# A graph layer's first stage with every block transposed by VectorE, fed by DMAs of 32 partitions

## The chip, the cores and the metric

The kernel runs on one core of a Trainium2 chip. The metric is the device time of one execution in microseconds (us). The kernel before was timed three times: median 2711.16 us, lowest 2710.58, highest 2712.56. All inputs and the output lie in HBM.

## The reference

`x` and `h` are 8192 x 128, `adj` is 8192 x 8192, all fp32. `adj` has few entries that are not zero, and is treated as dense.

```python
x1 = layernorm(x + 0.9 * (adj @ x) + 0.1 * h)                 # first stage
H  = x1 @ W.T + b;  s = H @ a_s;  r = H @ a_r                 # heads
e  = leaky_relu(adj * s + adj * r.T, 0.2)
att = softmax(where(adj > 0, e, -9e15), axis=1)
out = layernorm(x1 + att @ H)                                 # second stage
```

`adj` has 256 MiB and is read twice: once for `adj @ x`, once for the attention.

## The kernel before

The first stage walks over 16 groups of 512 rows of `adj`. For a group it forms `(adj @ x)` transposed, 128 features by 512 rows, as a sum over 64 blocks of 128 columns of `adj`. TensorE contracts over partitions, so each block of 512 rows x 128 columns has to be transposed first. It is then split in two fp32r parts, `ah` (rounded, by ScalarE, L370 and L373) and `al` (the rest, by VectorE, L456), and three matmuls of 512 columns each are summed in one PSUM bank: xh with ah, xl with ah, xh with al (L561 to L563).

Blocks are of two kinds, in a fixed alternation:

- T, 36 of the 64: a DMA of 128 partitions brings 1 MB in pieces of 2 KB (L298). TensorE transposes four squares of 128 x 128 into PSUM (L549).
- V, 28 of the 64: four DMAs of 32 partitions bring 256 KB each in pieces of 512 B (L303), for the partitions 0 to 31, 32 to 63, 64 to 95, 96 to 127 in this order. They place the four quarters of the columns so that VectorE's transpose of 32 x 32 squares (L447) gives the wanted block. The row order of `x` is permuted to fit (L280).

SP's queue sends all loads of `adj` and of `x`'s pieces, in an order written out by hand (`loads`). The ring `a_ring` has four slots of 1 MB, two for each kind, and a slot's next load waits until its blocks are transposed. GpSimd's queue sends the loads of the group's rows of `x` and `h` and the store of x1 (L325, L326, L338), and GpSimd works out four small factors per group (L330 to L336). The work on the group before (move, mix, turn, add, statistics, norm, heads, and r spread over the partitions into `r_wide`, L595 and L395) is placed at fixed steps between the blocks of the next group.

The second stage (L697 to L839) walks over 64 tiles of 128 rows. It loads chunks of 128 x 2048 of `adj` (8 KB pieces), forms the logits on ScalarE and VectorE (L191, L199), masks (L748), takes the exponentials (L713), transposes on TensorE (L815), copies out of PSUM (L705, L765) and multiplies by `Haug` in fp32 (L827). Of each fp32 matmul the trace shows two instructions: 4096 calls at L827 are 8192 of them. ScalarE's first two chunks of logits (`EARLY`) are worked out at the end of the first stage.

Of the kernel before, what the change touches and what calls it, by code (L numbers as in the profile page):

```python
# [38 lines left out]
def gnn_kernel(nc, x, adj, h, W, b, a_s, a_r, out):  # L39
# [8 lines left out]
    JW = 512  # L48
    LOADS = N // JW
    BPL = JW // P  # L50
    RING = 4
    TB = 5
    TURN_BANKS = 4
    LAG = 4

    V_LOADS = 7 * LOADS // 16
    T_LOADS = LOADS - V_LOADS
    V_BLOCKS, T_BLOCKS = V_LOADS * BPL, T_LOADS * BPL
    kinds = ["V" if ((k + 1) * V_BLOCKS + NB // 2) // NB > (k * V_BLOCKS + NB // 2) // NB else "T" for k in range(NB)]
    nth = [kinds[:k].count(kinds[k]) for k in range(NB)]  # L60
    step_of = {kind: [k for k in range(NB) if kinds[k] == kind] for kind in "TV"}
    x_block = [nth[k] + (T_BLOCKS if kinds[k] == "V" else 0) for k in range(NB)]
    load_order = sorted(((kind, c) for kind, loads in (("T", T_LOADS), ("V", V_LOADS)) for c in range(loads)),
                        key=lambda load: step_of[load[0]][load[1] * BPL])
    VLEAD = 2
    XBEFORE = 5
    XPIECE = JW
    XBLOCKS = XPIECE // P
    XPIECES = N // XPIECE
    first_step = [min(k for k in range(NB) if x_block[k] // XBLOCKS == i) for i in range(XPIECES)]  # L70
    piece_order = sorted(range(XPIECES), key=lambda i: first_step[i])
    Q = 32
    assert GROUPS % 2 == 0
# [18 lines left out]
    adj_groups = adj.rearrange("(g a p) j -> g p a j", a=SUB, p=P)  # L92
# [3 lines left out]
    x_squares = x.rearrange("(l q s r) f -> l q r s f", q=P // Q, s=JW // P, r=Q)  # L96
# [6 lines left out]
    with ExitStack() as ctx:  # L103
# [14 lines left out]
        r_wide = sb("r_wide", [P, N])  # L118
        Haug = sb("Haug", [P, NB, HC])
        a_ring = sb("a_ring", [P, RING * SUB * JW])  # L120

        square_slot = a_ring[:, :].rearrange("p (s m w) -> p s m w", s=RING, m=BANK // Q)


        with ExitStack() as place:
            xh = sb("xh", [P, N], F32R, place)
        t = [sb("t0", [P, N])]
        high = sb("high", [P, 2, CHUNKS])
        load_slot = a_ring[:, :].rearrange("p (s a j) -> p s a j", s=RING, a=SUB)
        chunk_slot = a_ring[:, 0:RING * CW].rearrange("p (s j) -> p s j", s=RING)  # L130

        x_raw = Haug[:, :, :].rearrange("p b c -> p (b c)")[:, 0:N]

        const_in = sem("const_in")
        x_in = [sem(f"x_in{i}") for i in range(XPIECES)]
# [3 lines left out]
        chunk_in = [sem(f"chunk_in{i}") for i in range(RING)]  # L139
# [5 lines left out]
        turned = sem("turned")  # L145
# [4 lines left out]
        prod_moved = sem("prod_moved")  # L150
        prod_turned = sem("prod_turned")
# [15 lines left out]
        r_moved = sem("r_moved")  # L167
# [38 lines left out]
        with L0:  # L206
# [5 lines left out]
            xl = sb("xl", [P, N], F32R, L0)  # L212
            ah = sb("ah", [P, TB, BANK], F32R, L0)
            al = sb("al", [P, TB, BANK], F32R, L0)
            vt = sb("vt", [P, 2, BANK], F32, L0)
# [3 lines left out]
            prod = sb("prod", [P, BANK], F32, L0)  # L219
# [3 lines left out]
            sr = sb("sr", [P, SUB, 2], F32, L0)  # L223
# [7 lines left out]
            PROD, M0, M1, M2 = range(TURN_BANKS, TURN_BANKS + 4)  # L231
# [4 lines left out]
            at = {name: k * NB // 64 for name, k in dict(  # L236
                move=2, mix=3, turn=5, add=7, stats=9, means=11, norm=16, x1t=20, x1tm=21, heads=24, headm=26,
                rturn=30, rmove=31).items()}

            def buf(k):  # L240
                return k % TB

            def slot_of(kind, c, odd):

                return (odd * (V_LOADS if kind == "V" else T_LOADS) + c) % 2 + (2 if kind == "V" else 0)

            def slot_loads(kind, c, g, odd):

                per_group = V_LOADS if kind == "V" else T_LOADS
                pairs = g // 2 if isinstance(g, int) else (g - odd) // 2  # L250
                return pairs * per_group + (odd * per_group + c) // 2 + 1

            def groups(eng, group):

                group(0, None, 0)
                for g in range(1, GROUPS):
                    group(g, g - 1, g % 2)

            WEIGHTS_AT = NB // 4
# [4 lines left out]
            def _(sp):  # L264
                xv = x.rearrange("(b p) f -> p b f", p=P)

# [6 lines left out]
                def x_piece(i):  # L273

                    to = x_raw[:, i * XPIECE:(i + 1) * XPIECE].rearrange("p (b f) -> p b f", f=F)
                    if i * XBLOCKS < T_BLOCKS:
                        sp.dma_start(to, xv[:, i * XBLOCKS:(i + 1) * XBLOCKS, :]).then_inc(x_in[i], 16)
                    else:
                        for q in range(P // Q):
                            sp.dma_start(to[q * Q:(q + 1) * Q], x_squares[i, q]).then_inc(x_in[i], 16)  # L280

                def loads(g, before, odd):
                    met = []
                    for kind, c in load_order:
                        first = step_of[kind][c * BPL]
                        if isinstance(g, int) and g == 0:
                            for i in piece_order:
                                if i not in met and first_step[i] <= first:
                                    x_piece(i)
                                    met.append(i)  # L290
                            if len(met) == 3:
                                weights()
                                met.append("weights")
                        slot = slot_of(kind, c, odd)
                        if kind == "T":

                            wait(sp, turned, (g * T_LOADS + c - 1) * BPL)
                            sp.dma_start(load_slot[:, slot], adj_groups[g, :, :, c * JW:(c + 1) * JW])\  # L298
                                .then_inc(slot_in[slot], 16)
                        else:  # L300
                            wait(sp, v_turned, (g * V_LOADS + c - 1) * BPL)
                            for q in range(P // Q):
                                sp.dma_start(square_slot[q * Q:(q + 1) * Q, slot], adj_squares[g, T_LOADS + c, q])\  # L303
                                    .then_inc(slot_in[slot], 16)
                groups(sp, loads)

                for c in range(RING):
                    if c < 2:
                        sp.wait_ge(turned, (GROUPS * T_LOADS - 1 + c) * BPL)
                    else:  # L310
                        sp.wait_ge(v_turned, (GROUPS * V_LOADS - 1 + c - 2) * BPL)
# [37 lines left out]
            def _(act):  # L349
# [5 lines left out]
                for i in piece_order[:2]:  # L355
                    x_hi(i)
# [505 lines left out]
```

## Time and profile before

| | |
|---|---|
| median of 3 runs | 2711.16 us |
| profiled execution | 2711.25 us, span 2709.5 us |
| PE busy | 2468.8 us (91%) |
| VectorE busy | 2271.9 us (84%) |
| ScalarE busy | 2034.3 us (75%) |
| GpSimd busy | 572.2 us (21%) |
| DMA | 565.06 MB, mean 209 GB/s |

The profile page has a strip of 40 slices (67.7 us each) with the busy share of each engine in tenths; slices 1 to 19 are the first stage, 21 to 40 the second. A busy share is no distance from the end: which wait ends last in each stage has to be read from the views below. The time outside the span is 1.75 us.

### The profile page before, as it was taken

How to read it: one execution, taken by the hardware profiler on the slowest of the kernel's cores; microseconds unless marked ns; L12 is line 12 of the kernel's file. 1: busy time of each engine (PE TensorE's matmuls, PEld its weight loads, DVE VectorE, ACT ScalarE, POOL GpSimd, SP SyncE). 2: the span in 40 equal slices, each digit the busy share in tenths (PEclk: the TensorE clock that was granted, in tenths of full speed). 3: DMA queues.
4: the chain of work that ended last, by engine and by line, in shares of the span. 5: the costliest groups of instructions: out<-in, count | busy, mean ns of one | idle time of the engine just before them, and what ended most of it. 6: DMA issues, size and time to landing. Idle time of an engine off the chain costs nothing.

```text
span 2709.5 us, 45243 instructions
## 1 busy us (share of the span) xinstructions
PE 2468.8 (91%) x17989; PEld 2246.7 (83%) x17989; DVE 2271.9 (84%) x2885; ACT 2034.3 (75%) x2115; POOL 572.2 (21%) x439
## 2 busy tenths in 40 slices
PE   5888888888888888888699999999999999999998
PEld 4666676667666766767599999999999999999998
DVE  5777787777877777767799999999999999999995
ACT  4554554555545554545799999999999999999996
POOL 0000000000000000000033333333333343333343
PEclk9999999999999999999799999999999999999999
DMA  9999999999999999999455555555555555555551
GB/s 219 236 231 219 225 233 230 203 231 225 237 219 214 224 220 228 215 207 223 177 193 195 211 213 207 202 193 194 198 213 211 209 197 193 194 202 212 210 209 71
DMA packets 366946, 565.06 MB, mean 209 GB/s; under 512 B 17424, under 2 KB 255120, under 8 KB 333968
## 3 DMA queue, kind: packets, MB, share of 16 engines
q1 hardware_dynamic: 358800, 541.19, 74.5%
q0 software_dynamic: 7936, 20.98, 2.6%
q8 instruction: 142, 2.33, 0.4%
q14 instruction: 68, 0.56, 0.1%
HBM read 553.72 MB, written 8.39 MB: 207 GB/s over the span
## 4 chain that ended last, share of the span: by engine, by line
PE 51%; DVE 0%; POOL 0%; ACT 0%; issue 0%; DVEq 0%; POOLq 0%; ACTq 0%
PE ps L827 34%; PE ps L815 17%; DVE t L748 0%; DVE t L199 0%; ACT t L713 0%; ACT t L191 0%; POOL o L690 0%; POOL out_x L693 0%; POOL rstd L686 0%; POOL ve L682 0%; DVE y L778 0%; DVE st L781 0%; DVE mv L783 0%; DVE rden L773 0%; DVE high L199 0%
## 5 line engine op out<-in xcount | busy, mean ns | idle before, releaser
L827 PE MATMUL ps<-Haug,pt 128*128 128x129 f32 x8192 | 1007.4, 275 | 0.0
L827 PEld LDWEIGHTS ps<-Haug,pt 128*128 128x128 f32 x8192 | 955.9, 191 | 6.6
L705 ACT COPY pt<-ps 128x1024 f32<-128x1024 f32 x448 | 688.1, 1536 | 9.2 <-PE ps L815 9.2
L713 ACT ACTIVATE t<-t,shift_bias 128x2048 f32<-128x2048 f32 x256 | 650.9, 2543 | 3.8 <-DVE t L748 3.8
L191 ACT ACTIVATE t<-r_wide,leak_cols 128x2048 f32<-128x2048 f32 x256 | 651.3, 2546 | 1.1 <-PEq L206 1.1
L748 DVE SCALAR_TENSOR_TENSOR t<-a_ring,t 128x2048 f32<-128x2048 f32 x256 | 578.2, 2285 | 0.0
L370 ACT CAST ah<-ps 128x512 fp32r<-128x512 f32 x576 | 335.7, 585 | 318.9 <-PE ps L549 298.0
L561 PE MATMUL ps<-ah,xh 128*128 128x512 f32 x1024 | 473.0, 462 | 109.8 <-DVE al L456 109.4
L815 PE MATMUL ps<-ident,t 128*128 128x128 f32 x4096 | 535.8, 274 | 15.2 <-ACT t L713 15.2
L373 ACT CAST ah<-vt 128x512 fp32r<-128x512 f32 x448 | 278.1, 621 | 288.9 <-DVE vt L447 256.0
L199 DVE CUSTOM_DVE_ANT_0 t<-a_ring,t,high 128x2048 f32<-128x2048 f32 x192 | 451.8, 2353 | 48.9 <-DVE high L199 37.6
L447 DVE STREAM_TRANSPOSE vt<-a_ring 128x512 f32<-128x512 f32 x448 | 314.8, 703 | 204.2 <-DMA a_ring<-in_adj 204.0
L815 PEld LDWEIGHTS ps<-ident,t 128*128 128x128 f32 x4096 | 461.8, 141 | 18.0 <-ACT t L713 15.6
L456 DVE TENSOR_TENSOR al<-ps,ah 128x512 fp32r<-128x512 f32 x576 | 388.0, 680 | 90.8 <-ACT ah L370 89.1
L549 PE MATMUL ps<-ident,a_ring 128*128 128x128 f32 x2304 | 366.3, 284 | 96.4 <-DMA a_ring<-in_adj 96.4
L549 PEld LDWEIGHTS ps<-ident,a_ring 128*128 128x128 f32 x2304 | 295.1, 146 | 190.6 <-DMA a_ring<-in_adj 115.7
L562 PE MATMUL ps<-ah,xl 128*128 128x512 f32 x1024 | 417.6, 408 | 0.0
L563 PE MATMUL ps<-al,xh 128*128 128x512 f32 x1024 | 416.0, 406 | 0.0
L561 PEld LDWEIGHTS ps<-ah,xh 128*128 128x128 f32 x1024 | 202.0, 197 | 152.3 <-DVE al L456 132.1
L682 POOL TENSOR_SCALAR ve<-mv 128x1 f32<-128x1 f32 x64 | 130.4, 2038 | 867.4 <-DVE mv L783 867.3
L456 DVE TENSOR_TENSOR al<-vt,ah 128x512 fp32r<-128x512 f32 x448 | 296.1, 661 | 6.2 <-ACT ah L373 6.0
L563 PEld LDWEIGHTS ps<-al,xh 128*128 128x128 f32 x1024 | 200.7, 196 | 47.2
(62 smaller groups left out, 1205.5 us busy)
## 6 DMA issues: line engine op xcount, KB each, us to landing
a_ring<-in_adj SPq DMA_DIRECT2D x400, 1024.0 KB, 6.3
a_ring<-in_adj SPq DMA_DIRECT2D x448, 256.0 KB, 9.5
xg<-in_x POOLq DMA_DIRECT2D x16, 256.0 KB, 5.8
hg<-in_L_gnn_h POOLq DMA_DIRECT2D x16, 256.0 KB, 8.3
x_scratch<-x POOLq DMA_DIRECT2D x16, 256.0 KB, 8.2
x1r<-x_scratch POOLq DMA_DIRECT2D x64, 64.0 KB, 2.6
out_x<-o POOLq DMA_DIRECT2D x64, 64.0 KB, 1.9
Haug<-in_x SPq DMA_DIRECT2D x9, 256.0 KB, 8.0
```

The lines of the kernel that those rows point to most:

```text
L191: act.activation(t[e][:, chunk(c)], r_wide[:, chunk(c)], ACT.Prelu, scale=1.0 / MASKED_BY, bias=leak_cols[:, i:i + 1], alpha=SLOPE).then_i ...
L199: dve.tensor_tensor_reduce(out=t[e][:, chunk(c)], in0=chunk_slot[:, c], in1=t[e][:, chunk(c)], scale=1.0, scalar=LEAST_SHIFT / MASKED_BY i ...
L456: dve.tensor_tensor(al[:, buf(k)], whole, ah[:, buf(k)], ALU.subtract).then_inc(lo_done, 1)
L549: last = pe.transpose(ps[:, nth[k] % TURN_BANKS, a * P:(a + 1) * P], load_slot[:, slot, a, j:j + P], ident[:, :])
L561: pe.matmul(ps[:, PROD], xh[:, cols], ah[:, buf(k)], start=(k == 0), stop=False)
L562: pe.matmul(ps[:, PROD], xl[:, cols], ah[:, buf(k)], start=False, stop=False)
L563: pe.matmul(ps[:, PROD], xh[:, cols], al[:, buf(k)], start=False, stop=(k == NB - 1))\
L705: act.copy(pt[:, q % 2], quota_ps[:, q % 2]).then_inc(moved, 1)
L713: act.activation(t[e][:, chunk(c)], t[e][:, chunk(c)], ACT.Exp, scale=-MASKED_BY, bias=shift_bias[:, e:e + 1]).then_inc(row_exp, 1)
L748: dve.scalar_tensor_tensor(out=t[e][:, chunk(c)], in0=chunk_slot[:, c], scalar=0.0, in1=t[e][:, chunk(c)], op0=ALU.is_le, op1=ALU.subtract)\
L815: last = pe.transpose(quota_ps[:, q % 2, n * P:(n + 1) * P], t[e][:, col:col + P], ident[:, :])
L827: last = pe.matmul(ps[:, OUT + e, 0:HC], pt[:, q % 2, n * P:(n + 1) * P], Haug[:, blk, :], start=(blk == 0), stop=(blk == NB - 1))
```

## The change

Only the first stage and the seam to the second are changed.

- All blocks are transposed by VectorE. Kind T and its TensorE transposes are gone.
- A unit of loading is 256 rows by 2048 columns: four DMAs of 32 partitions, 512 KB each, in pieces of 2 KB, sent in the order of partitions 0 to 31, 64 to 95, 32 to 63, 96 to 127. The ring has four slots of 2 MB. A group of 512 rows has 8 units. One VectorE transpose of 128 x 512 now takes two blocks of 256 rows ("spot"), 8 to a unit, 64 to a group.
- Five spots of eight are "S": ScalarE rounds, GpSimd (no longer VectorE) subtracts, and PE runs for each of the two blocks one fp32r matmul of 512 columns (xh with ah and al side by side) and one of 256 columns (xl with ah). The two halves of the 512 columns are summed afterwards (`sum_prod`). Three of eight are "F": not split, one fp32 matmul of 256 columns for each block.
- SP also sends the rows of x and h and the store of x1, which GpSimd sent.
- `r_wide` now lies in the ring's first two slots, so that r is spread for all groups at the end of the stage: 64 transposes on TensorE, 16 copies by ScalarE and VectorE in turn. The second stage's chunks use the other two slots.

```diff
-    V_LOADS = 7 * LOADS // 16
-    T_LOADS = LOADS - V_LOADS
+    HALVES = 2
+    UR = BANK // HALVES
+    MS = UR // Q
+    WQ = 512
+    QUARTERS = N // (QUADS * WQ)
+    KINDS = "SFSSFSFS"
+    VT, WT, TB = 4, 3, 5
...
-    adj_squares = adj.rearrange("(g m r) (l q w) -> g l q r m w", m=BANK // Q, r=Q, q=P // Q, w=P)
+    adj_squares = adj.rearrange("(g u m r) (l q w) -> g l u q r m w", u=HALVES, m=MS, r=Q, q=QUADS, w=WQ)
...
+                def unit_load(g, u):
+                    n = g * UNITS + u
+                    if n >= RING:
+                        sp.wait_ge(v_turned, (n - RING + 1) * PAIRS)
+                    for q in (0, 2, 1, 3):
+                        sp.dma_start(square_slot[q * Q:(q + 1) * Q, n % RING],
+                                     adj_squares[g, u // HALVES, u % HALVES, q]).then_inc(slot_in[n % RING], 16)
...
+                        if u == 6:
+                            rows_in(g)
+                        if g > 0 and u == 7:
+                            x1_store(g - 1)
...
+                def lo(g, k):
+                    i = s_spot(g, k)
+                    pool.wait_ge(hi_done, i + 1)
+                    pool.tensor_tensor(ab[:, i % TB, :, 1, :], vt[:, i % VT], ab[:, i % TB, :, 0, :], ALU.subtract)\
+                        .then_inc(lo_done, 1)
...
+                    dve.transpose(to.rearrange("p s (m r) -> p s m r", r=Q),
+                                  square_slot[:, n % RING, :, w:w + 2 * Q].rearrange("p m (s w) -> p s m w", s=2))\
+                        .then_inc(v_turned, 1)
...
+                def sum_prod(g):
+                    dve.wait_ge(prod_moved, g + 1)
+                    dve.scalar_tensor_tensor(out=prod[:, :, :], in0=prod_banks(g)[:, :, 1, :], scalar=1.0 - MIX,
+                                             in1=prod[:, :, :], op0=ALU.mult, op1=ALU.add).then_inc(prod_summed, 1)
...
-                    pe.matmul(ps[:, PROD], xh[:, cols], ah[:, buf(k)], start=(k == 0), stop=False)
-                    pe.matmul(ps[:, PROD], xl[:, cols], ah[:, buf(k)], start=False, stop=False)
-                    pe.matmul(ps[:, PROD], xh[:, cols], al[:, buf(k)], start=False, stop=(k == NB - 1))\
-                        .then_inc(multiplied, 1)
+                    if is_split(k):
+                        i = s_spot(g, k)
+                        pe.wait_ge(lo_done, i + 1)
+                        for s in range(2):
+                            pe.matmul(ps[:, bank], xh[:, l, s0 + s], ab[:, i % TB, s].rearrange("p k n -> p (k n)"),
+                                      start=(l == 0 and p == 0 and s == 0), stop=False)
+                            last = pe.matmul(ps[:, bank, 0:UR], xl[:, l, s0 + s], ab[:, i % TB, s, 0], start=False,
+                                             stop=(end and s == 1))
+                    else:
+                        i = f_spot(g, k)
+                        pe.wait_ge(v_turned, g * SPOTS + k + 1)
+                        for s in range(2):
+                            last = pe.matmul(ps[:, bank, 0:UR], xf[:, l, s0 - S_BLOCKS + s], wt[:, i % WT, s], start=False,
+                                             stop=(end and s == 1))
...
+                for g in range(4):
+                    turn_r(g)
+                turn_prod(GROUPS - 1)
+                for g in range(4, GROUPS - 1):
+                    turn_r(g)
+                turn_x1(GROUPS - 1)
+                heads(GROUPS - 1)
+                turn_r(GROUPS - 1)
```

## Rows read from the trace of the kernel before

**Rows 1.** The page's strip of 40 slices: DMA share and GB/s.

```profile
DMA  9999999999999999999455555555555555555551
GB/s 219 236 231 219 225 233 230 203 231 225 237 219 214 224 220 228 215 207 223 177 193 195 211 213 207 202 193 194 198 213 211 209 197 193 194 202 212 210 209 71
```

**Rows 2.** Windows: length, busy us of each engine, granted clock, DMA share, GB/s.

```profile
600.00:800.00 200.00, 172.36 (x918) 138.54 (x916) 155.87 (x276) 104.31 (x182) 8.89 (x14) 0.97 1.07 226
1000.00:1200.00 200.00, 169.89 (x883) 137.12 (x882) 146.85 (x261) 98.32 (x173) 8.89 (x14) 0.94 1.03 217
1700.00:2000.00 300.00, 300.00 (x2679) 297.88 (x2677) 283.92 (x252) 300.00 (x211) 110.94 (x69) 1.00 0.54 203
```

**Rows 3.** Waits of the whole span: us in total, times, longest.

```profile
DVE vt L447 <- DMA a_ring<-in_adj: 204.0, 81, 5.5
...
PEld ps L549 <- DMA a_ring<-in_adj: 115.7, 67, 4.3
```

**Rows 4.** Narrow windows of the first stage, columns as in Rows 2.

```profile
695.00:696.50 1.50, 1.50 (x11) 1.23 (x10) 1.50 (x4) 0.88 (x3) 0.00 (x0) 1.00 1.23 193
...
700.00:701.00 1.00, 0.07 (x1) 0.00 (x0) 0.51 (x1) 0.00 (x0) 0.00 (x0) 1.00 1.05 389
...
703.00:704.00 1.00, 1.00 (x9) 0.81 (x7) 1.00 (x2) 0.92 (x2) 0.00 (x0) 1.00 1.24 179
704.00:706.00 2.00, 2.00 (x15) 1.69 (x13) 2.00 (x5) 1.29 (x3) 0.00 (x0) 1.00 1.23 192
```

**Rows 5.** SP's queue in time: start, us, line, count.

```profile
704.40 0.39 SPq L298 DMA_DIRECT2D a_ring<-in_adj  x1
707.20 2.79 SPq L303 DMA_DIRECT2D a_ring<-in_adj  x4
```

**Rows 6.** Groups of instructions, shapes kept apart: count, busy us, mean ns, idle before.

```profile
L827 PE MATMUL ps<-Haug,pt 128*128 128x129 f32 x8192 | 1007.4, 275 | 0.0
...
L447 DVE STREAM_TRANSPOSE vt<-a_ring 128x512 f32<-128x512 f32 x448 | 314.8, 703 | 204.2 <-DMA a_ring<-in_adj 204.0
L456 DVE TENSOR_TENSOR al<-vt,ah 128x512 fp32r<-128x512 f32 x448 | 296.1, 661 | 6.2 <-ACT ah L373 6.0
...
L373 ACT CAST ah<-vt 128x512 fp32r<-128x512 f32 x448 | 278.1, 621 | 288.9 <-DVE vt L447 256.0 <-PE ps L563 22.2
```

**Rows 7.** PE in order of time, one window of the first stage: start, us.

```profile
704.90 0.40 PE L561 MATMUL ps<-ah,xh 128*128 128x512 f32 x1
705.14 0.40 PE L562 MATMUL ps<-ah,xl 128*128 128x512 f32 x1
```

**Rows 8.** The chain that ended last, in the second stage: start, us, instructions.

```profile
1330.06 1.79 PE ps L827 x16
1331.85 0.87 PE ps L815 x8
```

**Rows 9.** GpSimd's groups of instructions, columns as in Rows 6.

```profile
L334 POOL TENSOR_TENSOR away<-mv,rstd 128x4 f32<-128x4 f32 x16 | 3.2, 199 | 1.3
...
L318 POOL TENSOR_SCALAR_AFFINE_SELECT ident<-ones 128x128 f32<-128x128 f32 x1 | 0.3, 293 | 0.1
...
L316 POOL MEMSET ones<- 128x128 f32 x1 | 0.2, 205 | 0.3 <-POOLq L852 0.3
...
L320 POOL MEMSET power<- 128x4 f32 x1 | 0.1, 101 | 0.0
```

**Rows 10.** All engines in order of time at the seam between the stages: start, us.

```profile
1291.85 0.40 PE L563 MATMUL ps<-al,xh 128*128 128x512 f32 x1
...
1292.78 3.88 ACT L191 ACTIVATE t<-r_wide,leak_cols 128x2048 f32<-128x2048 f32 x2
...
1295.62 2.26 DVE L199 CUSTOM_DVE_ANT_0 t<-a_ring,t 128x2048 f32<-128x2048 f32 x1
1295.81 2.16 POOL L330 TENSOR_SCALAR ve<-mv 128x4 f32<-128x4 f32 x1 [59.88 <-DVE mv L480]
...
1306.38 1.12 PE L595 MATMUL ps<-ident,sr 128*128 128x128 f32 x4 [1.05 <-DVE sr L489]
...
1322.74 2.61 PE L815 MATMUL ps<-ident,t 128*128 128x128 f32 x11 [15.24 <-ACT t L713]
```

**Rows 11.** GpSimd in order of time in the first stage.

```profile
746.03 0.22 POOL L330 TENSOR_SCALAR ve<-mv 128x4 f32<-128x4 f32 x1 [7.16 <-DVE mv L480]
```

More of the change, by code:

```diff
@@ L229, in gnn_kernel @@
             off0 = sb("off0", [P, SUB], F32, L0)
-            PROD, M0, M1, M2 = range(TURN_BANKS, TURN_BANKS + 4)
+            M0, M1, M2, M3 = range(4, 8)
             PER = SUB // 2
             heads_ps = ps[:, M0:M0 + 2, 0:PER * (D + 2)].rearrange("p b (a c) -> p b a c", a=PER)
-            at = {name: k * NB // 64 for name, k in dict(
-                move=2, mix=3, turn=5, add=7, stats=9, means=11, norm=16, x1t=20, x1tm=21, heads=24, headm=26,
-                rturn=30, rmove=31).items()}
@@ new lines, in spot_of_f, with is_split, first_s @@
+            def spot_of_f(i):
+                g, rest = divmod(i, F_SPOTS)
+                unit, nth = divmod(rest, FULLS)
+                return g * SPOTS + unit * PAIRS + [p for p in range(PAIRS) if KINDS[p] == "F"][nth]
+            def is_split(k):
+                return KINDS[k % PAIRS] == "S"
+            def first_s(k):
+                return 2 * KINDS[:k % PAIRS].count("S") if is_split(k) else S_BLOCKS + 2 * KINDS[:k % PAIRS].count("F")
+            at = dict(move=10, mix=12, summed=18, turn=13, add=23, stats=24, means=25, pool=24, norm=29, x1t=27,
+                      x1tm=35, heads=32, headm=42)
@@ L282, in loads @@
[L282 to L304, printed above, removed]
@@ L404, in group @@
+                x_hi(0)
+                for g in range(GROUPS):
+                    for k in range(SPOTS):
+                        if is_split(k):
+                            hi(g, k)
+                        if g == 0 and k % (HALVES * PAIRS) == PAIRS and k // (HALVES * PAIRS) + 1 < QUARTERS:
+                            x_hi(k // (HALVES * PAIRS) + 1)
+                        if g == 0 and k == WEIGHTS_AT + 1:
                             weights()
-                        if before is not None:
+                        if g > 0:
@@ L419, in _ @@
+                for c in range(1, EARLY):
                     leaky(act, 0, 0, c)
-                for stage in (norm, move_x1t, move_r):
-                    stage(GROUPS - 1)
             @block.vector
@@ L507, in group @@
+                x_lo(0)
+                for g in range(GROUPS):
+                    for k in range(SPOTS):
+                        turn_squares(g, k)
+                        if g == 0 and k % (HALVES * PAIRS) == PAIRS and k // (HALVES * PAIRS) + 1 < QUARTERS:
+                            x_lo(k // (HALVES * PAIRS) + 1)
+                        if g == 0 and k == WEIGHTS_AT - 1:
                             weights()
[L508 to L510 removed]
+                        if g > 0:
+                            for name, stage in (("mix", mix), ("summed", sum_prod), ("add", add), ("stats", stats),
+                                                ("means", means), ("headm", move_heads)):
@@ L518, in _ @@
+                dve.wait_ge(heads_moved, last)
                 dve.tensor_scalar(leak_cols[:, 0:NB - SUB], sr_cols[:, 0:NB - SUB, 0], 1.0 / MASKED_BY, None, ALU.mult)\
                     .then_inc(leak_cols_done, 1)
-                for stage in (mix, add, stats, means):
-                    stage(GROUPS - 1)
+                mix(last)
+                sum_prod(last)
+                for g in range(1, GROUPS - 1, 2):
+                    move_r(g)
+                    if g == 3:
+                        add(last)
+                        stats(last)
+                        means(last)
```

352 lines of the change are left out of this document (152 added, 200 removed).

## The prediction

> **What bounds the kernel now.** I read the strip of slices first. In the first 19 slices the DMA engines are at nine tenths or more while only some 220 GB/s arrive; in the second stage they are at half and about 200 GB/s arrive [rows 1]. The windows say the same in figures: the first stage has a DMA share of 1.03 to 1.07 at 217 to 226 GB/s, the second 0.54 at 203, where PE fills the whole window [rows 2]. So the first stage is bounded by transfers that are slow for their engine time, the second by PE. The waits agree: in the first stage VectorE (204.0 us) and PE's weight loads (115.7 us) stand still for `a_ring` [rows 3]. No compute engine is full there: of 200 us PE has 170 to 172, VectorE 147 to 156, ScalarE 98 to 104 [rows 2].
>
> Why the transfers are slow is in the narrow windows. SP sends a T load at 695.7 or 704.4 and four V DMAs right behind it. Where T is on the way (700 to 701 us) 389 GB/s arrive at a share of 1.05; where V is (695 to 696.5, 703 to 704, 704 to 706) it is 193, 179 and 192 GB/s at a share of 1.23 or 1.24 [rows 4]. All engines are at work, at half the rate. V differs from T in two things: pieces of 512 B instead of 2 KB, and 32 partitions at a time instead of 128. The change mends the first and makes the second the rule. This is what the outcome hangs on.
>
> **DMA of the new first stage.** It moves 268.4 MB of `adj`, and 4.2 MB each for the pieces of x, the rows of x, the rows of h and the store of x1: 285.2 MB (now 1292 us at about 221 GB/s: 285.5). If the pieces' size is what halves V's rate, or if two halves of the partitions are written at once, the new loads go like T: 285.2 / 0.389 = 733 us. If the 32 partitions are what halves it and each half is written alone, they go like V: 285.2 / 0.190 = 1501 us. These are the ends. The order 0, 2, 1, 3 can only bring two halves together where one engine of the 16 is a DMA ahead of another, since each takes its share of every DMA in the same order. Each DMA is 32 KB for an engine, 1.3 us at T's rate and 2.8 us at V's, and four slots let 16 DMAs queue up, so that engines may drift apart by that much. I take a rate half way between the two, 290 GB/s: 285.2 / 0.290 = 983 us.
>
> The Trainium skill has a rule against this change: "SBUF — State Buffer", section "Door 1: The DMA port swizzle", has 16 ports of about 27.2 GB/s, of which partitions 0 to 31 reach eight, 32 to 63 the same eight, and 64 to 127 the others, hence 218 GB/s for one half at a time. The 179 to 193 GB/s of the V windows lie under this. By it the stage would take 285.2 / 0.218 = 1308 us if the halves never overlapped; with both halves in flight the rule has no objection.
>
> **VectorE.** Now 448 transposes and 1024 subtractions: 448 x 0.703 + 448 x 0.661 and 576 of the same kind from PSUM, about 1000 us. New: 1024 transposes of the same 128 x 512 x 0.703 = 720 us [rows 6]; the pattern with two blocks may cost the same or up to a few per cent more. With 16 x (mix, sum, add, statistics, heads), some 4.5 us each by the rows of like shape, 792 us, 6.2 us a unit of 128.
>
> **ScalarE.** 640 casts x 0.621 = 397 us instead of 614 [rows 6]. Not near the bound.
>
> **PE.** Successive fp32r matmuls of 512 columns start 0.24 us apart (704.90, 705.14) [rows 7]. In the second stage 16 fp32 instructions of 129 columns take 1.79 us, 0.112 each, and 8 transposes of 128 columns 0.87, 0.109 each [rows 8]. An S spot: 2 x (0.235 + a matmul of 256 columns, between 0.109 and 0.235; I take 0.125) = 0.72 us. An F spot: two calls of 256 columns, two instructions each as at L827 [rows 6]; twice the columns at 0.112 gives at most 0.224, 4 x 0.222 = 0.89 us. A unit is 5 x 0.72 + 3 x 0.89 = 6.3 us, 128 units 803 us, and with 12 transposes and 8 head instructions a group (35 us) 838 us. The 256-column unknown widens this to 818 to 979 us. The 2304 transposes of T go. PE is busy 85% at 7.7 us a unit, as now, and I leave the granted clock at its 0.94 to 0.97 [rows 2]; that is where 838 becomes about 880.
>
> **GpSimd.** 640 subtractions of 128 x 512 with two inputs, which no row shows. A memset goes from 101 ns at 4 columns to 205 at 128, 0.84 ns a column, a select with one input to 293, 1.55 ns a column; two inputs at 4 columns are 199 ns [rows 9]. From below 0.1 + 512 x 1.55 = 0.9 us (an input less), from above a further 0.84 ns a column for the second input and the 199 ns: 1.42 us. I take 1.2 us, near the middle: 6.0 us a unit, 768 us, with the norm's factors (2.1 us a group) 802; the ends are 610 and 945 us. The Trainium skill ("GPSIMD Engine Reference", section "Elementwise — side-by-side cycle accounting") has 4497 ns for such an operation of 2048 columns, from which a quarter, 1.12 us, is an estimate; the sum would be 51 us lower for GpSimd and the same for the stage.
>
> GpSimd can be held up by VectorE: a 4-column operation that takes 0.22 us in the first stage [rows 11] takes 2.16 beside a 2.26 us VectorE operation with two inputs in SBUF [rows 10]. The new first stage has VectorE almost only transposing, one input. I cost this at nothing; the ends are a rival below.
>
> **SP.** Four DMAs are issued in 2.79 us [rows 5]; the three others of a group add some 2 us. A unit needs 2.8 of 7.7 us. Its new wait for x1 stands before the next group's first load, but by then the ring is full; nothing lost unless the norm is late by more than three units.
>
> **Start and seam.** The first unit is 2 MB behind 1 MB of x, where the first load was 1 MB behind 256 KB: +10 us until VectorE starts. The last unit has 8 transposes and their spots behind its landing: +5 us. At the seam PE's first transpose of the second stage starts 30.5 us after the last matmul ends (1292.2 to 1322.7). Before, ScalarE started L191 at 1292.78. Now 14 of the 16 r spreads come ahead: 4 transposes take 1.12 us at the seam's low clock [rows 10], copies 0.6 to 0.7 us on two engines in turn. Between 14 x 0.35 (copies bound) and 14 x 1.12 (PE bound), 5 to 16 us; I take +10.
>
> **Sum.** DMA at 983 us is the longest of the stage (VectorE 792, GpSimd 802, PE 880). Now: last matmul ends at 1292, of which DMA is all but the first. Span = 983 + 10 + 5 + (30.5 + 10) + the second stage, 2709.5 - 1322.7 = 1386.8, unchanged = 2425 us; with 1.75 outside, 2427. The median shown equals the profiled execution within 0.1 us. That the four engines lie close adds some waits where two meet: +3, **2430 us**.
>
> **Rivals.**
> A, the forecast: halves overlap for much of the time, 250 to 389 GB/s. At best another engine takes over, PE at 838 to 880: 838 + 57 + 1387 = 2282 us. At 250 GB/s: 1141, 2585 us. For it: the queue holds 16 DMAs, so an engine can run ahead, and where it does both halves flow. Chance 0.58.
> B, the halves stay in step (the slower side): all 16 engines are in the same half at the same time, as in the V windows, and the order in turn changes nothing. V's 190 GB/s with 2 KB pieces somewhat better, say 205: 1391 + 57 + 1387 = 2835 us; at 190, 2945; at 218, 2752. It decides at the point where the rate falls under 285.2 / (1292 - 25) = 225 GB/s: below, slower than now. For it: V windows of 1.5 to 2 us, with a change of half within them, never show more than 193 [rows 4]. Against it: these loads turn after two DMAs, not after each, and a T load puts the engines in step between. Chance 0.20.
> C, partial drift, 215 to 250 GB/s: 2585 to 2770 us. Chance 0.17, of which faster 0.11, same 0.02, slower 0.04.
> D, VectorE's transposes and GpSimd's subtractions exclude each other: 8 x 0.703 + 5 x 1.2 = 11.6 us a unit, 1485 + 57 + 1387 = 2929 us. For it [rows 10]; against it, in the first stage GpSimd's operations keep their 0.2 us beside VectorE [rows 11]. Chance 0.05.
>
> **Chances and range.** Faster by over 0.2% (about what a measurement can tell here): 0.58 + 0.11 = 0.69. Within: 0.02. Slower: 0.20 + 0.04 + 0.05 = 0.29. The range goes from A's best, 2285, to 2775, C's end with the best of B; about 0.03 is left out below and 0.17 above. The likeliest case alone has 2285 to 2585.
>
> **What would show it.** Windows in the first stage: GB/s near 290 with a DMA share near 1 for A, near 200 with a share of 1.2 for B. The wait of VectorE's transposes for `a_ring`: some 1 to 1.5 us a unit in A, 4 in B. GpSimd's subtractions near 1.2 us (D: near 1.9). PE pitches 0.235, 0.125, 0.222. Seam: about 40 us from last matmul to first transpose. The forecast is wrong above all if engines do not drift apart.

## The result, and the profile after

Over 20 executions each, the changed kernel takes 2675.6 us in the median (2596.1 to 2735.5) and the kernel before 2712.5 (2684.8 to 2738.1). The ratio is 0.962, interval 0.956 to 0.968: faster. It is formed from the executions near the fastest of each kernel, which are only two of the changed kernel's 20; its own times spread over 5%, and the quotient of the two medians is 0.986. Both say faster, by 1.4 to 3.8% where 10.4% was forecast. The spread belongs to the result: the runs below that change how the loads reach the partitions change it too (1.4 us with 128 partitions, 9 us with a stop in each group). The profiled execution took 2692.2 us with a span of 2690.2, so it is one of the slower half.

The page of the changed kernel, strip of 40 slices of 67.3 us, in the order PE, GpSimd, granted clock, DMA share, GB/s:

```profile
PE   4778888777777777788699999999999999999998
...
POOL 3567776666666666676033443333334333333342
PEclk8788998888898888889799999999999999999999
DMA  9999999999999999997455555555555555555551
GB/s 202 211 220 239 264 269 216 220 217 218 217 219 216 235 216 223 225 257 228 153 211 206 207 194 194 195 199 211 211 206 207 194 194 195 199 211 212 206 208 70
```

DMA is still at nine tenths through the first stage, as in [rows 1], and still brings some 220 GB/s, although no piece of `adj` has 512 B any more. Two things are to be seen in the last line. The rate is 216 to 220 in nine slices of the first 18. And it climbs, from 202 to 269 over the first six slices, drops to 216 at once, and climbs again to 257 just before the end.

Windows of the same kernel: length, busy us and instructions of PE, PE's loads, VectorE, ScalarE, GpSimd, then granted clock, DMA share, GB/s.

```profile
300.00:400.00 100.00, 87.86 (x428) 74.03 (x426) 65.08 (x124) 41.27 (x71) 78.91 (x68) 0.93 1.04 269
400.00:500.00 100.00, 76.79 (x336) 63.30 (x336) 53.18 (x95) 33.08 (x56) 64.61 (x54) 0.86 1.07 218
...
350.00:355.00 5.00, 5.00 (x27) 4.20 (x26) 5.00 (x8) 2.81 (x6) 4.80 (x4) 1.00 1.06 353
378.00:382.00 4.00, 3.98 (x21) 3.23 (x20) 4.00 (x10) 2.10 (x4) 3.31 (x3) 1.00 0.60 110
640.00:645.00 5.00, 0.00 (x0) 0.00 (x0) 1.80 (x3) 0.62 (x1) 0.36 (x1) 0.76 1.07 216
```

At the same DMA share of 1.06 or 1.07 the engines bring 353 GB/s at 350 us and 216 at 640. Between the two lies a stretch at 378 us in which they had too little to do (share 0.60), and after it the rate is 218 for a long time. A full DMA share therefore does not say how much arrives.

The waits (total us, times, longest) and the groups of the first stage (mean ns of one), and the time from issue to landing:

```profile
ACT ab L366 <- DVE vt L446: 776.7, 496, 9.4
DVE vt L446 <- DMA a_ring<-in_adj: 526.3, 125, 9.2
POOL ab L327 <- ACT ab L366: 427.2, 148, 18.1
```

```profile
L327 POOL TENSOR_TENSOR ab<-vt,ab 128x512 fp32r<-128x512 f32 x640 | 807.3, 1293 | 428.1 <-ACT ab L366 427.2
...
L366 ACT CAST ab<-vt 128x512 fp32r<-128x512 f32 x640 | 393.3, 618 | 805.1 <-DVE vt L446 776.7 <-PE ps L558 18.8 <-PE ps L564 8.3
...
L446 DVE STREAM_TRANSPOSE vt<-a_ring 128x512 f32<-128x512 f32 x640 | 427.3, 679 | 526.4 <-DMA a_ring<-in_adj 526.3
...
L454 DVE SCALAR_TENSOR_TENSOR xhg<-hg,xg 128x512 f32<-128x512 f32 x16 | 24.3, 1519 | 0.0
```

```profile
a_ring<-in_adj SPq DMA_DIRECT2D x512, 512.0 KB, 15.1
```

VectorE's wait for `a_ring` has grown from 204.0 us [rows 3] to 526.3, and the waits of ScalarE and GpSimd are in the main the same wait handed on. That is 4.1 us for each of the 128 units, the number that the prediction gave as the mark of its rival B.

The end of the first stage, all engines in order of time (start, us):

```profile
1258.61 0.71 DVE L446 STREAM_TRANSPOSE vt<-a_ring 128x512 f32<-128x512 f32 x1 [7.27 <-DMA a_ring<-in_adj]
...
1268.71 1.02 PE L564 MATMUL ps<-wt,xf 128*128 128x256 f32 x4
1269.39 0.58 PE L556 MATMUL ps<-ab,xh 128*128 128x512 f32 x1
...
1269.93 0.39 PE L556 MATMUL ps<-ab,xh 128*128 128x512 f32 x1
1270.15 0.28 PE L558 MATMUL ps<-ab,xl 128*128 128x256 f32 x1
...
1275.62 2.81 PE L602 MATMUL ps<-ident,sr_cols 128*128 128x128 f32 x24 [0.83 <-DVE a_ring L493]
...
1303.29 3.68 PE L818 MATMUL ps<-ident,t 128*128 128x128 f32 x16 [15.57 <-ACT t L716]
```

The last unit has landed at 1258.6 us, counted from the start of the span, so the stage's 285.2 MB came at 285.2 / 1.2586 = 227 GB/s. The last matmul ends at 1270.4, PE's first transpose of the second stage starts at 1303.3, and the second stage takes 1386.9 us (before: 1386.8 [rows 10]). 1258.6 + 11.8 + 32.9 + 1386.9 = 2690.2.

### The profile page after: what moved, and what is told of

It reads as the page before. It is cut to its first block, busy times and chain, and to the rows that moved or that the text cites. A ratio compares the mean times of both kernels' runs of the same rounds, so it can differ in the third digit from the quotient of the medians.

```text
span 2690.2 us, 41870 instructions
## 1 busy us (share of the span) xinstructions
PE 2364.5 (88%) x16709; PEld 2182.0 (81%) x16709; DVE 2009.7 (75%) x2433; ACT 1820.9 (68%) x1711; POOL 1331.9 (50%) x1031
## 4 chain that ended last, share of the span: by engine, by line
PE 51%; DVE 0%; POOL 0%; ACT 0%; issue 0%; DVEq 0%; POOLq 0%; ACTq 0%
PE ps L830 34%; PE ps L818 17%; DVE t L751 0%; DVE t L192 0%; ACT t L716 0%; ACT t L184 0%; POOL o L693 0%; POOL out_x L696 0%; POOL rstd L689 0%; POOL ve L685 0%; DVE y L781 0%; DVE st L784 0%; DVE mv L786 0%; DVE rden L776 0%; DVE high L192 0%
## 5 line engine op out<-in xcount | busy, mean ns | idle before, releaser
L327 POOL TENSOR_TENSOR ab<-vt,ab 128x512 fp32r<-128x512 f32 x640 | 807.3, 1293 | 428.1 <-ACT ab L366 427.2
L366 ACT CAST ab<-vt 128x512 fp32r<-128x512 f32 x640 | 393.3, 618 | 805.1 <-DVE vt L446 776.7
L556 PE MATMUL ps<-ab,xh 128*128 128x512 f32 x1280 | 624.4, 509 | 239.9 <-POOL ab L327 239.0
L446 DVE STREAM_TRANSPOSE vt<-a_ring 128x512 f32<-128x512 f32 x640 | 427.3, 679 | 526.4 <-DMA a_ring<-in_adj 526.3
L184 ACT ACTIVATE t<-a_ring,leak_cols 128x2048 f32<-128x2048 f32 x256 | 650.4, 2542 | 4.5 <-PEq L199 4.5
L556 PEld LDWEIGHTS ps<-ab,xh 128*128 128x128 f32 x1280 | 273.3, 214 | 342.8 <-POOL ab L327 211.8
L564 PE MATMUL ps<-wt,xf 128*128 128x256 f32 x1536 | 450.2, 421 | 15.2 <-DVE wt L446 15.2
L558 PE MATMUL ps<-ab,xl 128*128 128x256 f32 x1280 | 388.0, 303 | 0.0
L564 PEld LDWEIGHTS ps<-wt,xf 128*128 128x128 f32 x1536 | 298.0, 214 | 62.5 <-DVE wt L446 16.5
L558 PEld LDWEIGHTS ps<-ab,xl 128*128 128x128 f32 x1280 | 274.4, 214 | 13.0
L446 DVE STREAM_TRANSPOSE wt<-a_ring 128x512 f32<-128x512 f32 x384 | 258.0, 672 | 9.7 <-PE ps L564 9.6
## 6 DMA issues: line engine op xcount, KB each, us to landing
a_ring<-in_adj SPq DMA_DIRECT2D x512, 512.0 KB, 15.1
```

Source lines behind the costliest of these rows:

```text
L184: act.activation(t[e][:, chunk(c)], r_wide[:, chunk(c)], ACT.Prelu, scale=1.0 / MASKED_BY, bias=leak_cols[:, i:i + 1], alpha=SLOPE).then_i ...
L327: pool.tensor_tensor(ab[:, i % TB, :, 1, :], vt[:, i % VT], ab[:, i % TB, :, 0, :], ALU.subtract)\
L446: dve.transpose(to.rearrange("p s (m r) -> p s m r", r=Q), square_slot[:, n % RING, :, w:w + 2 * Q].rearrange("p m (s w) -> p s m w", s=2))\
L556: pe.matmul(ps[:, bank], xh[:, l, s0 + s], ab[:, i % TB, s].rearrange("p k n -> p (k n)"), start=(l == 0 and p == 0 and s == 0), stop=False)
L558: last = pe.matmul(ps[:, bank, 0:UR], xl[:, l, s0 + s], ab[:, i % TB, s, 0], start=False, stop=(end and s == 1))
L564: last = pe.matmul(ps[:, bank, 0:UR], xf[:, l, s0 - S_BLOCKS + s], wt[:, i % WT, s], start=False, stop=(end and s == 1))
```

## Experiments

Theory P, which the runs are to test: DMAs of 32 partitions reach only one half of the way into SBUF, partitions 0 to 63 or 64 to 127, so loads for the two halves have to be on the way together for more than the 216 to 220 GB/s above. In one queue that happens only as far as some DMA engines are ahead of others; these leads grow slowly by drift, and are lost when the engines run dry and start together. Below, all kernels are edits of the changed one unless a section says otherwise; where nothing else is said, times are medians of four executions, and the kernel before took 2710 to 2720 us beside them.

**All 128 partitions.**

```diff
+    plain = adj.rearrange("(G m p) (c w) -> G c p m w", m=MS, p=P, w=WQ)
...
-                    for q in (0, 2, 1, 3):
-                        sp.dma_start(square_slot[q * Q:(q + 1) * Q, n % RING],
-                                     adj_squares[g, u // HALVES, u % HALVES, q]).then_inc(slot_in[n % RING], 16)
+                    for j in range(4):
+                        sp.dma_start(square_slot[:, n % RING, 2 * j:2 * j + 2], plain[n // 16, n % 16, :, 2 * j:2 * j + 2])\
+                            .then_inc(slot_in[n % RING], 16)
```

> The changed kernel with each unit's four DMAs of 512 KB, still in pieces of 2 KB and from SP, spread over all 128 partitions instead of 32. What they bring is not arranged as the transposes want it, so the product is wrong; all else, and all work of the engines, is as in the changed kernel. Theory P (32 partitions reach half of the way into SBUF, and the 16 engines stand in the same half most of the time): narrow windows near 380 GB/s where loads are queued, VectorE's wait for a_ring falls from 526 us to under 120, the first stage becomes bound by PE and GpSimd at 6.4 to 7.3 us a unit, and the kernel takes 2310 to 2400 us. Rival Q (the loads are slow for another reason, such as SP's queue or the 32 KB pitch of the pieces): it stays within 2% of 2676 us, with 218 GB/s.

Measured: 2312.9 us (2312.0 to 2313.5), ratio 0.850 (0.848 to 0.852). Its strip of GB/s, a row of its groups and of its waits, windows, and its DMA issues:

```profile
GB/s 299 378 333 322 333 327 326 333 327 323 315 333 331 330 331 116 194 225 199 181 223 206 179 218 211 182 210 219 182 204 223 185 196 224 191 188 225 197 182 81
```

```profile
DVE wt L447 <- PE ps L565: 88.2, 217, 1.3
```

```profile
100.00:200.00 100.00, 97.27 (x514) 83.84 (x513) 85.27 (x146) 49.97 (x86) 97.12 (x84) 1.00 0.98 340
...
500.00:502.00 2.00, 2.00 (x12) 1.76 (x11) 1.55 (x3) 0.94 (x2) 2.00 (x2) 1.00 1.06 409
```

```profile
a_ring<-in_adj SPq DMA_DIRECT2D x512, 512.0 KB, 5.9
```

Same number of DMAs, same size, pieces of the same size, same queue. What differs is the partitions and which pieces of `adj` make up a unit (1024 rows by 512 columns instead of 256 by 2048; each DMA still takes 256 rows of 2 KB), and 363 us are gone. Where loads are queued, 409 GB/s arrive. VectorE hardly waits for `a_ring` any more, only 88 us for PE, and GpSimd and PE are busy 96 to 97% of the windows of 100 us. Rival Q falls. This run is also the prediction's forecast A at its best, 2282 us, with DMA out of the way: it came within 1.4% of that, so the engines' terms of the sum stood, in total.

**The same in pieces of 512 B.**

```diff
+    plain = adj.rearrange("(G m p) (i C v) -> G C p m i v", m=MS, p=P, i=4, v=P)
...
+                        sp.dma_start(square_slot[:, n % RING, :, j * P:(j + 1) * P],
+                                     plain[n // 16, n % 16, :, :, j]).then_inc(slot_in[n % RING], 16)
...
```

> Like the run with DMAs of 128 partitions, but in pieces of 512 B. What is brought is again not arranged as the transposes want it. It asks how much of the slowness of the old V loads (190 GB/s) was their pieces. If the 32 partitions were all of it: over 300 GB/s and 2310 to 2400 us. If the pieces were all of it: 190 GB/s, 2900 us. From the trace of before (the shortest V stretches at the start of a load reach well over 218 GB/s together with T) I expect 300 to 330 GB/s, 2320 to 2420 us.

Measured (two executions): 2431.1 us, ratio 0.896 (0.888 to 0.904). One window:

```profile
500.00:600.00 100.00, 88.15 (x435) 73.36 (x434) 70.81 (x124) 43.23 (x73) 84.92 (x71) 0.97 1.19 290
```

Small pieces have a price of their own, 290 GB/s at a share of 1.19 against 409. They are not the larger part of what made V slow: V had the same pieces and 179 to 193 [rows 4], and with pieces of 2 KB on 32 partitions it is still 216 to 220. My 300 to 330 GB/s was too high by little, and the time is 11 us above my range.

**Partitions 64 to 127 from a second queue.** The first four units stay with SP. ScalarE's wait in `hi` covers the transposes that free the slot.

```diff
-                    for q in (0, 2, 1, 3):
+                    for q in ((0, 2, 1, 3) if n < RING else (0, 1)):
...
+                        if k % PAIRS == PAIRS - 1 and g * UNITS + k // PAIRS + RING < GROUPS * UNITS:
+                            n = g * UNITS + k // PAIRS + RING
+                            for q in (2, 3):
+                                act.dma_start(square_slot[q * Q:(q + 1) * Q, n % RING],
+                                              adj_squares[n // UNITS, n % UNITS // HALVES, n % UNITS % HALVES, q])\
+                                    .then_inc(slot_in[n % RING], 16)
```

> The changed kernel with partitions 0 to 63 of each unit (from the fifth on) sent from SP and partitions 64 to 127 from ScalarE's queue, right after its last rounding of the unit four before. Theory P: each engine has work of both halves at once and takes it in turn, so both halves are written at the same time; 300 to 380 GB/s where loads are queued, VectorE's wait for a_ring under 200 us, 2330 to 2460 us. Rival U (an engine finishes one queue's DMA before it takes the other's, or both queues march in step): 218 GB/s stays, 2650 us or more; ScalarE's time to issue, 2 x 0.6 us a unit, costs nothing in either.

Measured: 2469.5 us (2436.7 to 2551.5), ratio 0.908 (0.900 to 0.915).

```profile
GB/s 211 250 295 301 298 303 277 296 301 292 289 291 296 295 290 291 195 203 195 190 198 213 214 201 194 190 204 213 215 198 193 189 208 214 213 196 190 191 212 77
```

```profile
DVE vt L452 <- DMA a_ring<-in_adj: 184.2, 51, 11.2
```

The rate is near 295 GB/s from the third slice on, and no slice falls back to 218. Both figures of the expectation were missed, though: 295 GB/s instead of 300 to 380, and 10 us above the range. Rival U falls: work of both queues is on the way together. By its median this is the fastest kernel of the study that computes the reference, faster than both kernels of the change.

In windows of 4 us the rate is not even: from the third slice to the end of the loads it lies between 196 and 370 GB/s, in a pattern that comes back with every group. Two windows of 2 us:

```profile
500.00:502.00 2.00, 0.97 (x5) 0.60 (x4) 0.61 (x1) 1.92 (x5) 2.00 (x3) 1.00 1.05 353
512.00:514.00 2.00, 2.00 (x13) 1.76 (x12) 2.00 (x4) 1.09 (x2) 2.00 (x3) 1.00 1.12 204
```

From 480 to 500 us it is 322 to 365, and it falls after SP's queue has sent the group's rows of `x` and `h` (494.1 to 500.5 us), which ScalarE's queue does not send. That these loads put the two queues out of level fits the trace, but no run shows it.

**Order 0, 1, 2, 3**, two DMAs of a half in a row.

```diff
-                    for q in (0, 2, 1, 3):
+                    for q in (0, 1, 2, 3):
```

> The changed kernel with the quarters sent in the order 0, 1, 2, 3, so that two DMAs of one half of the partitions follow each other, then two of the other. Theory P with drift (the halves overlap only where one engine has drifted a DMA or so ahead of the one with which it shares its way in): an engine must now be twice as far ahead for the same overlap, so the rise above 218 GB/s is slower, and it is 10 to 60 us slower than the changed kernel, at 2690 to 2740 us. Rival R (it is the order in turn that keeps the engines in step): faster than 2650 us.

**DMAs of 256 KB**, eight a unit.

```diff
...
+                    for part in range(2):
+                        for q in (0, 2, 1, 3):
+                            m = slice(part * MS // 2, (part + 1) * MS // 2)
+                            sp.dma_start(square_slot[q * Q:(q + 1) * Q, n % RING, m],
+                                         adj_squares[g, u // HALVES, u % HALVES, q, :, m]).then_inc(slot_in[n % RING], 16)
...
```

> The changed kernel with DMAs of half the size, 256 KB, eight a unit, halves of the partitions in turn after each. Theory P with drift: half the lead is now enough for the same overlap, so the rate rises above 218 GB/s sooner: 240 to 290 GB/s on average, 2440 to 2620 us. Rival S (the gain from overlap is a matter of the queue's depth in descriptors, not of the length of a DMA): the same as the changed kernel within 20 us. Rival T (SP's issuing, 0.5 to 0.7 us each, becomes what is late): slower than 2680 us.

**DMAs of 128 KB**, sixteen a unit, the same edit with `range(4)` and quarters of `MS`.

> DMAs of 128 KB, sixteen a unit, halves in turn after each: a quarter of the changed kernel's length. The theory of drift (the overlap is an engine's lead over the length of its part of a DMA) has the rate rise again over the 256 KB kernel, whose three timings of the series (two DMAs of a half in a row 2756 us, 512 KB 2676, 256 KB 2573) fall by some 90 us a step: 2470 to 2560 us. Against it stands SP's issuing: sixteen DMAs at 0.4 to 0.5 us are 6.4 to 8 us a unit, above the 6.4 us of the engines' work; if that is late instead, the time is 2450 to 2600 us with VectorE waiting for a_ring while the DMA share in windows falls under 0.9.

The series, by how much of a half comes in a row:

| In a row | Median, us | Range | Ratio to before |
|---|---|---|---|
| 1 MB (order 0, 1, 2, 3) | 2755.9 | 2640.9 to 2808.4 | - |
| 512 KB (the change, 20 runs) | 2675.6 | 2596.1 to 2735.5 | 0.962 (0.956 to 0.968) |
| 256 KB | 2573.5 | 2549.4 to 2582.0 | 0.944 (0.939 to 0.950) |
| 128 KB | 2497.6 | 2493.4 to 2509.2 | 0.918 (0.915 to 0.920) |

The strips of the first, third and fourth:

```profile
GB/s 198 207 208 203 210 213 213 225 239 252 267 229 207 211 218 233 246 226 219 140 211 194 193 193 212 213 209 194 193 193 211 213 209 195 193 194 211 212 211 71
```

```profile
GB/s 213 229 238 288 331 290 294 273 249 234 242 272 239 275 240 241 239 175 201 202 198 201 201 201 199 200 199 199 200 198 200 202 204 205 205 205 204 205 205 74
```

```profile
GB/s 224 246 267 289 267 270 274 271 266 271 277 268 264 263 281 263 261 181 205 195 201 195 197 195 200 208 209 207 209 208 199 198 199 197 195 197 206 208 207 75
```

From row to row the median falls by 80, 102 and 76 us, and the spread of the times shrinks. The first step is the weak one: four executions of the 1 MB kernel reach down to 2640.9 us, into the range of the changed kernel, and their median is 16 us above the range that I expected. The other two steps are clear of the spread: the ranges do not overlap. The climb is steeper the shorter the DMA: at 1 MB in a row the rate needs 11 slices to 267 GB/s, at 512 KB six to 269, at 256 KB five to 331. Rivals S and T fall, and R by the median. At 128 KB the rate is flat near 267, and what limits it there seems to be another thing: SP's queue sends without a gap.

```profile
543.63 55.24 SPq L295 DMA_DIRECT2D a_ring<-in_adj  x112
```

That is 0.49 us for each, 7.9 us a unit of 2.1 MB, 266 GB/s, the rate that is seen; the single loads of rows between them take 0.43 and 0.51 us, where the changed kernel's SP stands some 2 us in each issue. The sign that I had set for it (share under 0.9) was not seen, the windows of 100 us have 1.01 to 1.07. Why the share stays full when the issuing is late is not shown.

**A stop in each group.**

```diff
+                    if u == 0 and g > 0:
+                        sp.wait_ge(slot_in[(n - 1) % RING], 16 * QUADS * ((n - 1) // RING + 1))
```

> The changed kernel, with one wait more: SP sends the first unit of each group after the first only when the unit before it has landed, so that all 16 DMA engines run dry and start again together, 15 times. Theory P with drift and reset (the engines' leads grow slowly and are lost when they start together): the rate cannot climb beyond a group's length of drift, 215 to 230 GB/s throughout, no slices of 260 and more; with some 2 to 4 us of empty queue each time it is 2690 to 2790 us, slower than the changed kernel. Rival V (leads survive a stop, or the rate's rise has another cause): the strip still climbs to 260 GB/s somewhere and only the 15 stops of 2 to 4 us are added to it.

Measured: 2806.7 us (2801.9 to 2810.5), ratio 1.035 (1.029 to 1.041).

```profile
GB/s 205 204 208 210 211 209 210 209 208 210 216 209 207 210 202 200 215 209 210 185 185 203 216 201 188 204 214 203 188 205 215 201 188 205 215 201 188 207 214 81
```

```profile
428.81 1.84 SPq L286 DMA_DIRECT2D x_scratch<-x  x1
442.44 53.59 SPq L295 DMA_DIRECT2D a_ring<-in_adj  x28
```

No slice is above 216, and the times agree to 9 us where the changed kernel's spread over 139. Rival V falls in its main point. The time is 17 us above my range: SP is still for 11.8 us at such a stop (430.6 to 442.4), though the engines work off what is queued in most of it. Windows of 2 us from 450 to 464 us have 205 to 216 GB/s, so the loss is in the rate, not in the stop alone.

The traces without a stop can be asked the same. In windows of 4 us, the changed kernel's DMA share falls under 0.9 at three places where the rate had risen, 376, 940 and 1236 us, and the rate drops behind each (at a fourth, 704 us, it was near 218 already). The kernels with 1 MB and with 256 KB in a row have two such places each, with the same outcome. Before, at and behind such a place, first in the changed kernel, then in the one with 256 KB:

```profile
1184.00:1236.00 52.00, 45.88 (x219) 38.85 (x220) 36.81 (x66) 23.59 (x41) 44.24 (x38) 0.90 1.06 304
1236.00:1240.00 4.00, 4.00 (x22) 3.37 (x21) 2.58 (x7) 1.25 (x2) 2.76 (x3) 1.00 0.84 159
1240.00:1252.00 12.00, 9.50 (x43) 7.57 (x42) 7.95 (x15) 4.92 (x8) 9.26 (x9) 0.92 1.01 202
```

```profile
840.00:872.00 32.00, 28.23 (x146) 23.68 (x145) 25.70 (x47) 15.39 (x28) 27.17 (x25) 0.98 1.06 308
876.00:880.00 4.00, 4.00 (x23) 3.51 (x22) 2.55 (x7) 1.24 (x2) 3.74 (x4) 1.00 0.60 122
880.00:912.00 32.00, 25.55 (x123) 21.57 (x122) 17.71 (x31) 11.08 (x19) 22.93 (x20) 0.95 1.06 241
```

They show one thing more, which theory P has not. Each of these places comes 5 to 11 us after SP has sent the group's loads of rows of `x` and `h` (at 369.7, 929.3 and 1230.5 us in the changed kernel, at 871.2 in the other). The largest rise of the changed kernel comes behind such loads too: 230 GB/s from 1120 to 1164 us, where SP sends them, and 305 from 1184 to 1230. Between them the rate does climb slowly: 229 GB/s in the 4 us from 200 us on, 246 in the 4 us from 236 on. And one drop needs no empty queue: in the kernel with 256 KB the rate falls from 338 (300 to 332 us) to 277 (352 to 392) behind such loads at 330.3 us, with a share of 1.11 in between. So these loads, and not drift alone, may be what sets the engines apart. The run with stops cannot tell the two, as each of its stops stands right behind them.

**Two queues, varied.** The next two edits are shown against the two-queue kernel. With DMAs of 256 KB in both queues:

```diff
-                            for q in (2, 3):
+                            for m in (slice(0, MS // 2), slice(MS // 2, MS)):
+                                for q in (2, 3):
...
```

> Both cures at once: partitions 0 to 63 from SP and 64 to 127 from ScalarE's queue, and DMAs of 256 KB. Theory: with two queues an engine has both halves at hand, so the length of a DMA matters little; 290 to 340 GB/s, 2380 to 2480 us. If what keeps the two-queue kernel at 290 GB/s is that one queue is at times empty while the other has a long DMA, shorter ones help: under 2440. ScalarE now issues four DMAs a unit, some 2 us of its 6.4: not late.

Measured: 2491.9 us (2439.7 to 2532.3), ratio 0.903 (0.894 to 0.912): no better than with 512 KB, and 12 us above my range. Its rate is 306 to 313 GB/s in slices 3 to 7 and 243 to 261 in slices 13 to 17. In two queues shorter DMAs gave no clear gain; what holds two queues at 295 was not their length.

With both halves in each queue, in opposite order (SP 0 and 2, ScalarE 3 and 1):

```diff
-                    for q in ((0, 2, 1, 3) if n < RING else (0, 1)):
+                    for q in ((0, 2, 1, 3) if n < RING else (0, 2)):
...
-                            for q in (2, 3):
+                            for q in (3, 1):
```

> Two queues, each with both halves in opposite order: SP sends partitions 0 to 31 and then 64 to 95, ScalarE 96 to 127 and then 32 to 63. If each engine takes one packet of each queue in turn, the two queues stand in opposite halves only as long as they are level; ScalarE sends some us later than SP, so they will often not be: 218 to 290 GB/s, slower than the kernel with one half for each queue, 2450 to 2600 us. If being level is restored by the queues themselves, it is as fast or faster, 2380 to 2450 us.

Measured: 2606.1 us (2602.2 to 2612.4), ratio 0.962 (0.955 to 0.968), at 220 to 261 GB/s. So most of the gain isn't from a second queue as such, but from each half having a queue of its own: 137 us lie between the two orders. My range of 2450 to 2600 was missed by 6 us.

## Why the prediction was wrong, point by point

- **What bounds it, and what the change hangs on: right.** DMA bounded the first stage and still does, and whether it would rest on the 32 partitions was the open point. The run with 128 partitions settles it: there the kernel takes 363 us less.
- **DMA, the term that failed.** "I take a rate half way between the two, 290 GB/s: 983 us." It was 227 GB/s and 1259 us, 276 us more than the term; no other term of the sum was off by more than 10 us. The reason that I gave for a drift ("four slots let 16 DMAs queue up") was right in kind and wrong in size. It took the room in the ring for the lead that the engines have. A load lands 15.1 us after its issue, at one load each 2.46 us (1259 / 512), so by estimate about six are on the way and not 16; and the leads come over hundreds of us and are lost within a few, for which the sum had no term. Half way between the ends was no estimate of a rate; rows stood against it, the V windows at 179 to 193 GB/s [rows 4], and I gave them to rival B alone.
- **Half of the partitions alone.** The trace has 216 to 220 GB/s in nine slices and 216 in the window at 640 us. The Trainium skill, "SBUF — State Buffer", "Door 1: The DMA port swizzle", has 218 GB/s for one half; the trace agrees. The 1308 us that the prediction worked out from it were nearer than my 983: the stage took 1259.
- **Rivals.** The outcome lies in C, "partial drift, 215 to 250 GB/s: 2585 to 2770 us", for which I had 0.17, and its threshold of 225 GB/s for no change holds: at 227 the profiled execution is 0.7% faster. Of B's signs the 4 us of wait a unit were seen and the rate nearly (216 to 220, "near 200" said); its share of 1.2 was not, it is 1.07. A's rate, and more, is seen in short stretches only (353 GB/s). I put C as a band between two cases, not as what the climb and the loss of leads would make.
- **VectorE: right.** 0.679 and 0.672 us a transpose, 685 us instead of 720. The pattern with two blocks costs nothing.
- **ScalarE: right.** 0.618 us, 393 us.
- **PE: right.** 512 columns start 0.24 us and 256 columns 0.12 us apart, as taken. Where PE runs without idle time a unit takes 6.1 us (6.3 taken), read in the run with 128 partitions from the second F spot of one unit to that of the next:

```profile
505.24 1.02 PE L565 MATMUL ps<-wt,xf 128*128 128x256 f32 x4
511.36 1.02 PE L565 MATMUL ps<-wt,xf 128*128 128x256 f32 x4
```

With 0.71 for an S spot that leaves (6.12 - 5 x 0.71) / 3 = 0.86 us for an F spot, 0.89 taken. From its start to the next start an F spot shows only 0.68 (1268.71 to 1269.39), but the instruction behind it is then 0.42 us ahead of its follower and not 0.24: it waits for the rest.

- **The clock: wrong.** I left it at 0.94 to 0.97. The two windows of 100 us above, with PE idle for loads, have 0.93 and 0.86; with 128 partitions, where it is kept busy, it is 1.00. It costs nothing here, as PE is not the bound.
- **GpSimd: right, a little low.** 1.293 us in the mean, 1.2 taken. With 128 partitions, where one takes 1.25 us (17 in 21.27 us), it and PE are nearest to the bound: 128 units x 5 x 1.25 = 800 us, and PE's 6.12 us a unit make 783. The Trainium skill's page "GPSIMD Engine Reference" ("Elementwise — side-by-side cycle accounting"), from which 1.12 us was estimated, is 10% under the 1.25.
- **GpSimd and VectorE exclude each other (rival D): no, for transposes.** In the run with 128 partitions GpSimd does 17 subtractions in 21.27 us while VectorE is busy 86%. An operation with two inputs in SBUF does take longer: `mix` (L454) takes 1.519 us in the mean instead of 0.68, and 3.2 us with 128 partitions, where GpSimd is hardly ever idle. In the changed kernel that is 13 us of VectorE's time, which waits for loads 526 us anyway.
- **SP: right** in that its issuing is not what bounds the stage, though it stands in each issue for some 2 us; with the 128 KB loads it takes 0.49.
- **Start: no term of its own** (PE's first work is at 20.9 us instead of 9.2, +10 taken, and VectorE's first transpose at 18.0 instead of 18.8; but SP's first load goes out at 0.8 us, and the 1258.6 us count it already), **end low** (11.8 us from the last landing to the last matmul; 5 taken on top of the end before), **seam too high**: 32.9 us instead of 30.5, +2.4 where I took +10. The r transposes run at full clock, 24 in 2.81 us, 0.47 for four instead of the 1.12 of the idle PE [rows 10].

## What stays open

Which engines share a way, and why one drifts ahead of another, no view shows: the trace doesn't name the engine of a packet. That they come back in step when they run dry is borne out by the run with stops and by the windows beside it, but it is not the only way to a drop; whether the leads grow by drift or are made by the loads of rows is open, and a kernel without these loads in SP's queue would tell. Why two queues stay at 295 GB/s and not 400 wasn't found either; the swing in each group points at the same loads.

## What to carry to other kernels

Before a load is split by partitions, ask what half of the partitions can take, and read it from a stretch where such loads stand alone: a full DMA share at half the GB/s, 1.07 at 216 here against 1.06 at 409, says that the place of the transfers costs the time and not their amount. If a layout forces 32 partitions at a time, give each half its own queue; if there is only one queue, make the DMAs short and turn after each, down to where issuing them becomes late (128 KB here). When a price lies between two ends that are two mechanisms, take the one that the rows show and not the middle.

## What I had not expected

- The rate of a saturated queue is no constant of its loads: 202 GB/s in a slice and 353 in a window of 5 us with the same DMAs in one execution, and 2596 to 2736 us between executions.
- A second queue is worth more than issue time. The Trainium skill, "DMA: Bandwidth & Descriptors", section "Issuing engines are not separate DMA queues", says that starting DMAs from several engines only saves the time on the sequencer. Here the same DMAs in two queues gave 277 to 303 GB/s in 14 slices, where in one queue nine slices have 216 to 220 and SP's issuing was not the bound; the measurement decides.
- By the estimate above, about six DMAs of 512 KB are on the way at a time, where the ring has room for 16.
- Pieces of 512 B cost 290 GB/s against 409 on all partitions, with a DMA share of 1.19 against 1.06.
